# A graph kernel: four of a step's eight look-ups ahead of the preceding step's sums, four behind them

### What does this kernel compute?

```python
def segment_sum(src, seg, n): return jax.ops.segment_sum(src, seg, num_segments=n)
# L0, twice: a mean over the edges of each (target node, edge type), 65 types
seg = dst * 65 + edge_type
agg = segment_sum(h[src], seg, N * 65).reshape(N, 65, 64)
cnt = segment_sum(ones, seg, N * 65).reshape(N, 65, 1)
conv = relu(einsum('nrd,rdk->nk', agg / maximum(cnt, 1), W) + h @ root + bias)
h = conv + relu(h @ res_W + res_b)
# L1: cosine of both ends of an edge as its weight
Wh = h @ W + b;  Wr, Wc = Wh[row], Wh[col]
sim = sum(Wr * Wc, -1) / maximum(norm(Wr) * norm(Wc), EPS)
prop_pos = segment_sum((base * relu(sim))[:, None] * Wc, row, N)
prop_neg = segment_sum((base * -relu(-sim))[:, None] * Wc, row, N)
out = scale * (c[0] * prop_pos + c[1] * prop_neg + c[2] * Wh)
# L2: attention
score = s_src[src] + s_dst[dst]
e = exp(leaky_relu(score, 0.2))
h_prime = segment_sum(e[:, None] * h[dst], src, N) / segment_sum(e, src, N)[:, None]
out = elu(h_prime)
# L3: two propagations with a degree norm, then combined @ W.T + b
```

### What does the change do?

`look_up` is split into halves of four tiles. The first half of step s+1 now stands between the transposes of s+1 and the sums of s, and waits for the first half of the turned masks and for the first weighing instruction of step s, the one that reads `found`; the second half stands where all eight stood. Before, the look-ups waited for both halves of the turned masks and for all weighing instructions of step s. The signal that `found` is complete still comes from the last look-up, and the block offsets are loaded into registers ahead of the first half.

```diff
-                def look_up(s):
-                    offsets = load_blocks(nc, ENG.PE, own_row, s.g, 1 if ow == 1 else WIDE)
-                    pe.wait_ge(turned_out, s.g * 2 + 2)
-
-                    wait_positive(pe, weighed, s.g * KW)
+                def look_up(s, half, offsets):
+                    pe.wait_ge(turned_out, s.g * 2 + (half + 1))
+                    if half == 0:
+
+                        wait_positive(pe, weighed, (s.g - 1) * KW + 1)
                     each = G // halves
-                    for j in range(G):
+                    for j in range(4 * half, 4 * half + 4):
                         mm = pe.matmul(found[:, j // each, (j % each) * ow:(j % each) * ow + ow], mask_t[:, j, :],
                                        own[:, bass.ds(offsets[j], ow)], start=(j % each == 0), stop=(j % each == each - 1),
                                        skip_group_check=True)
-                    mm.then_inc(found_s, 1)
+                    if half == 1:
+                        mm.then_inc(found_s, 1)
...
                 def step(s):
                     if looks and not s.last(1, NG):
                         transposes(s.next())
+                        offsets = load_blocks(nc, ENG.PE, own_row, s.next().g, 1 if ow == 1 else WIDE)
+                        look_up(s.next(), 0, offsets)
                     sum_up(s)
                     if looks and not s.last(1, NG):
-                        look_up(s.next())
+                        look_up(s.next(), 1, offsets)
```

More of the change, by code:

```diff
@@ L376, in _ @@
                     transposes(Step(0, 0, 0))
-                    look_up(Step(0, 0, 0))
+                    offsets = load_blocks(nc, ENG.PE, own_row, 0, 1 if ow == 1 else WIDE)
+                    look_up(Step(0, 0, 0), 0, offsets)
+                    look_up(Step(0, 0, 0), 1, offsets)
                 over_steps(pe, NG, step)
```

### Where does the old version spend its time?

The page is one execution under the profiler, slowest core; times in us unless marked ns, Lnnn a source line. Parts: engine busy times, 40 slices in busy tenths (PEclk is TensorE's granted clock), DMA queues, the critical chain, the costliest instruction groups (busy, mean ns, idle before and its releaser), DMA issues. The chain is left out here.

```text
span 17100.1 us, 187744 instructions
## 1 busy us (share of the span) xinstructions
PE 10166.5 (59%) x47588; PEld 8583.0 (50%) x47589; DVE 6356.1 (37%) x8776; ACT 2105.8 (12%) x4597; POOL 11780.9 (69%) x12590
## 2 busy tenths in 40 slices
PE   6703488888682444437888868888834444344444
PEld 3302388877332333327777758888723333333333
DVE  8887844444202222234444442222231111211111
ACT  5500011111460000011111111111100000000000
POOL 2377777777677777737777757777657777677775
PEclk9855555555795555555555555555555555555555
DMA  8700011111691111121111131111211111111111
GB/s 268 276 2 10 5 26 26 26 26 26 215 314 26 26 26 26 26 41 30 27 27 27 27 27 27 27 27 27 25 30 28 28 28 28 33 28 28 27 28 28
DMA packets 788014, 854.98 MB, mean 50 GB/s; under 512 B 329788, under 2 KB 617212, under 8 KB 787708
## 3 DMA queue, kind: packets, MB, share of 16 engines
q0 software_dynamic: 392288, 368.31, 12.2%
q1 hardware_dynamic: 395676, 486.09, 8.7%
HBM read 395.97 MB, written 457.57 MB: 50 GB/s over the span
## 5 line engine op out<-in xcount | busy, mean ns | idle before, releaser
L262 POOL DMA_INDIRECT prop_rows<-node_table,prop_index x3520 | 3329.1, 946 | 1284.2 <-issue 1084.1
L262 POOL DMA_INDIRECT typed_rows<-typed_table,typed_index x3520 | 3329.2, 946 | 1154.4 <-issue 1122.7
L363 PE MATMUL prop_sums<-prop_rows,prop_mask 128*128 128x64 f32 x7040 | 1615.2, 424 | 2651.7 <-DMA prop_rows<-node_table,prop_index 2651.7
L363 PEld LDWEIGHTS prop_sums<-prop_rows,prop_mask 128*128 128x128 f32 x7040 | 1534.6, 330 | 2907.4 <-issue 2907.4
L363 PE MATMUL typed_sums<-typed_msg,typed_mask 128*128 128x64 f32 x7040 | 1542.2, 410 | 1597.5 <-DVE typed_msg L421 1326.3
L363 PEld LDWEIGHTS typed_sums<-typed_msg,typed_mask 128*128 128x128 f32 x7040 | 1463.6, 317 | 1872.7 <-issue 1872.7
L262 POOL DMA_INDIRECT cosine_rows<-node_table,cosine_index x1760 | 1664.7, 946 | 809.4 <-issue 519.7
L262 POOL DMA_INDIRECT attention_rows<-node_table,attention_index x1760 | 1664.6, 946 | 741.5 <-issue 716.8
L1261 POOL DMA_INDIRECT order_b<-move_b_what,move_b_at x1664 | 1637.1, 984 | 649.9 <-issue 562.5
L390 DVE TENSOR_TENSOR prop_mask<-rec_a,prop_held 128x1024 f32<-128x1024 f32 x440 | 537.1, 1221 | 3617.7 <-PE prop_sums L363 3617.6
L363 PE MATMUL attention_sums<-attention_msg,attention_mask 128*128 128x65 f32 x3520 | 807.6, 421 | 266.6 <-DVE attention_msg L461 266.6
(11 more groups left out here) (308 smaller groups left out, 14163.4 us busy)
## 6 DMA issues: line engine op xcount, KB each, us to landing
typed_table<-y_buf SPq DMA_DIRECT2D x442, 448.0 KB, 3.5
typed_table<-spare SPq DMA_DIRECT2D x440, 448.0 KB, 3.6
typed_rows<-typed_table,typed_index POOLq DMA_INDIRECT x3520, 2.4
prop_rows<-node_table,prop_index POOLq DMA_INDIRECT x3520, 2.4
cosine_rows<-node_table,cosine_index POOLq DMA_INDIRECT x1760, 2.4
attention_rows<-node_table,attention_index POOLq DMA_INDIRECT x1760, 2.4
order_b<-move_b_what,move_b_at POOLq DMA_INDIRECT x1664, 2.1
node_table<-tab SPq DMA_DIRECT2D x8, 1666.0 KB, 15.8
```

Source lines behind the costliest of these rows:

```text
L262: pool.indirect_dma_start(rows[s.slot][:, j, :], None, table, bass.IndirectOffsetOnAxis(ap=index[s.slot][:, j:j + 1], axis=0),).then_inc(g ...
L363: mm = pe.matmul(sums[s.slot][:, bass.ds(regions[j], aw)], mask[s.slot][:, j, :], what, start=False, stop=(j == G - 1), skip_group_check=True)
```

### How fast was the old version?

| what | value |
|---|---|
| time, median of 3 | 17106.94 us |
| profiled execution: its time, its span | 17102.71 us, 17100.1 us |
| busy in the span | TensorE 59%, weight loads 50%, VectorE 37%, ScalarE 12%, GpSimd 69% |
| TensorE busy, granted clock, 2900 to 3300 us (typed) | 347.84 of 400 us, 0.53 |
| the same, 8500 to 9000 us (cosine) | 416.29 of 500 us, 0.59 |
| the same, 10500 to 11000 us (attention) | 444.40 of 500 us, 0.50 |

### What was predicted before the run?

It took GpSimd's eight gathers, about 10.0 us a step, to bound the look-up passes after the change. Nine tenths of attention's 92 us and cosine's 71 us, nothing for typed, made about 140 us: 16968 us, 8 in 10 between 16920 and 17050.

### Faster or slower?

The edit hardly moved the run time (-0.48%).

The kernel takes 17023.37 us after the change, the median of five runs (17023.18 to 17025.23), against 17106.05 us before in the same comparison: 82.7 us less, a ratio of 0.9952 with a 95% interval of 0.9941 to 0.9964.

A forecast was written before the change was run, and what follows sets the result against it.

The forecast's parts named there:

- the gathers would then set the step: Attention and cosine: without the floor, steps would be 9.3 and near 9.5 us, below GpSimd's floor, which then sets the step.
- the floor: GpSimd in typed, cosine and attention: eight gathers a step, 0.95 us each with 0.30 us between, about 10.0 us at least.
- the full floor: Steps brought down to GpSimd's gather limit over 219 intervals: attention gives back 92 us, cosine 71 us, typed 22 us.
- nine tenths: Share counted of the gains in attention and cosine, with nothing for typed: about 140 us.
- The steps estimated for the new order without the floor: Loop between TensorE and VectorE after the move: 9.3 us attention (10.35 - 1.75 + 0.7), near 9.5 cosine, 9.95 typed.
- Typed was taken for no gain: Typed: transposes must still wait for the mask, so 9.95 us a step, the floor again; 22 us possible, nothing counted.
- a danger: Moved look-ups hold up the sums, 1.1 us a step: typed 11.05 us, near 17370 us in all; slower 0.05.

### Why was the prediction right in direction and too high in size?

**The main cause.** Moving half of a step's look-ups ahead of the preceding step's sums takes them out of the loop of look-ups, weights and sums, which had set the step in cosine and attention. With both halves put back behind the sums and all else of the change kept, the kernel took 17107.11 us, the time before; with the half ahead it takes 17023.37 us. The waits so removed are 27 us in cosine and 53 us in attention, by the gaps between GpSimd's gathers with and without the move, and nothing in typed.

**That the gathers would then set the step** was right. After the change GpSimd issues gather after gather, 0.94 us each with 0.30 us between, and beyond that only pauses and the last steps are left, which have nothing to do with the look-ups. With one of eight gathers left out, the changed kernel fell by 459 us to 16564.7 us, which it couldn't if TensorE set the step. The Trainium skill, in "Perfetto Trace Analysis", section "What 'DMA-bound' means", describes a kernel that is bound on the issuing engine's sequencer, whose track is solid with DMA slices, and says that these slices show descriptor generation and not data movement. This trace agrees in that GpSimd's row holds gather behind gather, 0.94 of every 1.25 us, and the rows land 2.4 us after issue (median); what a slice consists of, no run here shows.

**The term that was mis-sized is the floor.** The prediction took 10.0 us a step from the spacing of two gathers in one undisturbed step (eight times 1.25 us). Two losses stand on top of it, neither touched by the change. Every 112 gathers GpSimd pauses for some 1.74 us more, 15 times in each pass, 26 us or 0.12 us a step. And in the last steps of cosine and attention the gathered rows take 10 to 15 us to land instead of 2.4, which costs 13.4 us in cosine and about 12.2 us in attention. So the mean step under the gathers is 10.09 us in typed and, by the look-ups, 10.20 us in the other two, whose last look-ups also come late, about 9 us after the start of the last gather, where in typed they come 1.6 us before it. The 92 us (attention) and 71 us (cosine) that the full floor was to give back became 51 and 27 us. The prediction counted nine tenths of them as about 140 us; nine tenths of 163 us are 147 us, so its 16968 us should have been 16960 us by its own terms, and 17023.37 us were measured. The profile before showed most of it: typed ran at 10.11 us a step though GpSimd waited for another engine for 0.9 us of the whole pass; that mean, not 10.0, was the floor to use, and the last steps' late landings stood in the same trace.

**The steps estimated for the new order without the floor** (half of the look-ups ahead) came near, but only one by the way that the prediction took. It gave 9.3 us for attention, 9.5 for cosine and 9.95 for typed; with one of eight gathers left out, where the floor is out of the way in the new order, they ran at 9.23, 9.36 and 9.84 us. In attention the reasoning held: the moved look-ups and the clearing were to end 0.7 us after the weights are ready, the sums start 0.67 us after it, and the clock was 0.50 before and after. In cosine the 9.5 us leaned on attention's sum, and the clock fell from 0.59 to 0.50, which it did not foresee: TensorE was busy for 399.90 of 400 us. In typed it was luck: the prediction took the 0.11 us above its floor of 10.0 us for the loop of TensorE and VectorE, of which the new order was to win a little. They were GpSimd's pauses, the old order's loop is under 8.9 us, and the new order's is longer.

**Typed was taken for no gain, and the reason was half right.** The new order there is in truth the slower one: with one of eight gathers left out the order before the change (all look-ups behind the sums) runs typed at 8.88 us a step, where the gathers still lead, and the new order at 9.84. With eight gathers both lie under the floor, so the cost of at least 0.96 us a step doesn't show. The prediction named a danger that the moved look-ups lengthen typed by making TensorE stand. The lengthening is real, and the gathers hide it; but TensorE stood for about 20 of 400 us in both orders, and what differs is the time of one of its instructions, 228 ns at a granted clock of 0.50 against 206 ns at 0.57. That was not foreseen.

### What carries over to other kernels?

Work out a floor from the mean over a stage in which that engine is never kept waiting, not from the spacing inside one clean step: rare pauses and the last steps are why 83 us came of the 139 us expected. Where an order of work is judged under a floor, lower the floor once (here by leaving out one gather of eight) to see what the order itself is worth, and look whether the lowered floor is out of the way in both orders. The new order was worth 246 us in all, with one of three passes against it; in typed the old order still ran at the lowered floor, so its loss there is a least value. Should the gathers of this kernel ever get cheaper, these runs speak for the old order in typed and the new one in cosine and attention; a kernel with both was not run.

### What did the runs show of the hardware?

The pauses of GpSimd go by number and not by time. From the first pause of a pass on (after 113 gathers with eight a step, after 220 with seven) they come every 14 steps with eight gathers and every 16 steps with seven, each time after 112 gathers, in all three passes and both orders, whether the 112 gathers took 141.5 us (typed after the change) or 165.7 us (attention in the order before, with seven). What makes them was not tried.

TensorE's granted clock was lower in the new order in cosine and typed; in attention it was 0.50 in both (10500 to 11000 us, 444.40 us busy before and 453.32 us after). In cosine, 8500 to 9000 us, it was 0.59 before the change. By the busy time in that stretch, before and after (the columns are the length, the busy time of TensorE, its weight loads, VectorE, ScalarE and GpSimd with their instructions, and then the granted clock, the DMA share and GB/s):

```profile
8500.00:9000.00 500.00, 416.29 (x2005) 378.51 (x2004) 248.88 (x539) 62.50 (x147) 368.01 (x391) 0.59 0.14 27
...
8500.00:9000.00 500.00, 470.52 (x2025) 421.51 (x2026) 251.46 (x548) 63.15 (x149) 372.75 (x396) 0.50 0.16 28
```

The 2005 instructions of before took 208 ns each, and the 2025 of after 232 ns each; of a step of 10.2 us TensorE is now busy 9.6 us against 8.6 us. The change thus pays about a microsecond of TensorE time a step, which stays hidden under the gathers. In the changed kernel with one of eight gathers left out, cosine has the same clock with TensorE busy almost without a gap:

```profile
8000.00:8400.00 400.00, 399.90 (x1767) 369.37 (x1767) 223.16 (x475) 55.10 (x131) 283.79 (x302) 0.50 0.16 26
```

The granted 0.50 is the lower of the clock's two levels, 1.2 GHz. In cosine before the change, single stretches of sums ran in 2.13 us instead of 3.67 us, here behind 1.70 us of idle time, while other sums, behind 1.56 us, took 3.67 us:

```profile
8002.14 3.67 PE L363 MATMUL cosine_sums<-cosine_msg,cosine_mask 128*128 128x64 f32 x16 [1.56 <-DVE cosine_msg L448]
...
8013.06 2.13 PE L363 MATMUL cosine_sums<-cosine_msg,cosine_mask 128*128 128x64 f32 x16 [1.70 <-DVE cosine_msg L448]
```

The Trainium skill, in "TensorE: Matmul & The Clock Gate", section "What's actually happening", says that "the default state is throttled, and activity releases the throttle." By busy time as the profile counts it, the rows here don't bear that out: the stretch that was busy for 399.90 of 400 us has the lower clock, and cosine before, with gaps, the higher, though attention before, with gaps too, has the lower. Busy time can't decide it, as an instruction that runs at the lower clock is itself longer: in typed with seven gathers TensorE was busy for 381.29 of 400 us at 0.50 and for 379.01 us at 0.57. Why the clock differs was not tried.
